# Reordering the vector and scalar work of one pipelined turn in a decoder layer: blends between the gatings, sums' reciprocal before unit 5's product, the quantised chunk normalised first

## The chip, the cores and the metric

The kernel runs on one core of a Trainium2 chip. The metric is the device time of one execution in microseconds (us). Before the change it is 1345.11 us, the median of three runs (1342.74 to 1347.43).

## The reference, cut to what matters

A decoder layer on x of 4 sequences x 512 tokens x 512 features, in three residual parts:

```python
x = x + attn(layernorm(x))      # RWKV-like: r, w, k, v, g from token-shifted blends, then a scan
x = x + xattn(layernorm(x))     # latent cross attention to 64 context rows, 16 heads, softmax
x = x + ffn(layernorm(x))       # absmax-quantised activations, ternary weights, Hadamard transform
# attn:  delta = shift(x) - x;  z = tanh((x + delta*mu_x) @ Wx1);  m_i = z_i @ Wx2_i
#        w = tanh((x + delta*m_w) @ Ww1) @ Ww2 + bw;  k = (x + delta*m_k) @ Wk;  v, r, g alike
#        S_t = S_(t-1) * exp(-exp(w_t)) + k_t v_t ;  o_t = r_t (S_(t-1) + bonus k_t v_t)
#        out = groupnorm(o) * silu(g) @ Wo
# ffn:   q = round(x * 128 / absmax(x));  h = silu(q @ Wgate) * (q @ Wup)
#        out = quantised(hadamard(h, 2048)) @ Wdown
```

The Hadamard transform over 2048 elements is done as four butterfly stages over the 16 blocks of 128 (on DVE) and a product with a 128x128 Hadamard matrix for each block (on PE, after a transposition).

## The kernel before, in words

The tokens are cut into eight chunks of 256 (four sequences, two halves h). Each chunk goes through three roles: "ahead" (normalisation, low-rank products, the five blends and projections), "scan" (the state scan over eight units, group norm, output product) and "back" (cross attention of the chunk scanned before, then the feed-forward part, in two tiles i = 0, 1 of 128 tokens). A turn works on up to three chunks at once, one in each role. `steps` (line 290) calls `turn` ten times: two turns that fill the pipeline, six full turns (a loop of three passes with two turns each) with all three roles, one without "ahead", and one with "back" alone. In full turns the flag `cross_now` is set: the cross attention of "back" runs beside the scan of "scan".

Every engine has its own `turn` function: PE (line 756), ACT (1115), DVE (1563), POOL (1784), and SP for the DMAs (384). Each is a fixed list, written out by hand; an engine executes its list strictly in order, and the engines meet only at semaphores. There is no planner.

What the change touches:

- **Normalisation on ACT.** `normalised` (943) computes (x - mean) * rstd for two tiles, one instruction each at line 946. The ahead chunk's goes into `xn`, which shares memory with the gate tile, so it first waits for POOL's gated products (`og_done`). The back chunk's goes into `xn2`; DVE takes its absolute maximum (`k_scales`, 1499, reduction at line 1502), ACT scales and rounds (`k_round`, 1059), DVE finishes the rounding (1513), and PE transposes (`k_quantized`, matmuls at line 690), behind the scan chunk's output product `f_out` (its matmuls have line 440 with `wp`).
- **The scan on DVE.** For each unit u of 0 to 7, `f_states` (1389) resets a column and runs four scans (line 1414); `f_outputs` (1421) multiplies by r (line 1430), and PE sums over heads (`f_reduce`, line 598). `f_scan` is one after the other. Between the units DVE takes the score maxima (`k_scores`, 1473) for ACT's exponentials (1041), and `k_sums` (1476, reciprocal at line 1479) inverts the softmax sums of one tile once ACT has finished that tile's exponentials. POOL (`k_attn`, line 1781) multiplies by it, and PE transposes the result (`k_attn_turned`, line 665).
- **Blends and gatings on DVE.** PE's list in this stage is: gate and up products for blocks 0 and 1, the low-rank product `f_low_rank`, gate and up for 2 and 3, the small products `mus` for w and k, then for v (line 538), the projections of w and k (line 440, 24 instructions in one row), `f_decay` (569), and then `k_hadamard` (transpositions at 715, products at 724), which begins only after butterfly stage 3 on DVE. DVE's part: `k_gated` (1523, silu times up, one instruction per block), `k_butterfly` (1537 add, 1538 subtract), `blend` (1369, the mu tile in PSUM times delta, two instructions), `add_x` for k (1352). POOL does `add_x` for w, v, r, g (1752). The banks are fixed: product `w1` takes the bank of mu k's first half, and `mus` for v takes the banks of mu w.

DVE's order in that stage before, in a full turn:

```python
k_gated(k, 0, range(0, 4)); k_butterfly(k, 0, 0)
blend(p, "w");              k_butterfly(k, 0, 1)
blend(p, "k"); add_x(p, "k")
k_butterfly(k, 0, 2);       blend(p, "v")
# moments and joined of the scanned chunk, then
k_butterfly(k, 0, 3)
```

Of the kernel before, what the change touches and what calls it, by code (L numbers as in the profile page):

```python
# [90 lines left out]
def decoder_layer(nc, x, ctx_t, ctx_roll, pack, pairs, ffn, out):  # L91
    COL, PACK_W = packing()
    ctx = ExitStack()
    with ctx:
# [10 lines left out]
        xin = [sb(f"xin{h}", [P, CT, D]) for h in range(2)]  # L105
# [794 lines left out]
        def _(act):  # L900
# [42 lines left out]
            def normalised(n, t, side, per, k, src, dst):  # L943
                act.wait_ge(s[f"nmr_{side}"], per * n + k + 1)
                for i in range(CT):
                    f(dst[:, i, :], src[:, i, :], ACT.Identity, bias=t.nmr[:, i:i + 1],  # L946
                      scale=t.rstd[:, i:i + 1]).then_inc(s[f"xn_{side}"], 1)
# [108 lines left out]
            def k_round(n):  # L1056
                act.wait_ge(s["small"], NSMALL * n + SMALL["qs"])
                for i in range(CT):
                    f(xn2[:, i, :], xn2[:, i, :], ACT.Identity, bias=magic, scale=qs[:, i:i + 1]).then_inc(s["qm_done"], 1)
# [55 lines left out]
            def turn(scan, back, ahead):  # L1115
                n, k, p = number(scan), number(back), number(ahead)
                fold_now, quantize_now = not scan and not back, scan and not back
                cross_now = scan and back
                cross_last = scan and not ahead
                if cross_now:  # L1120
                    k_turned(k)
                if scan:
                    f_bonus(n)
                if cross_now:
                    k_exp(k, SCORES[0:2])
                    load_v(k, back[0], 0)
                    k_exp(k, SCORES[2:4])
                    load_v(k, back[0], 1)
                    for i in range(CT):
                        k_attn_turned(k, i)  # L1130
                if quantize_now:
                    for pair in range(4, 7):
                        fold(pair)
                if scan:
                    f_square(n)
                if quantize_now:
                    fold(7)
                if ahead:
                    deviation(p, sf, "f", 1, 0)
                if scan:  # L1140
                    f_std(n)
                if scan:
                    f_affine(n)
                if back:
                    deviation(k, sk, "b", 2, 1)
                if ahead:
                    if scan:
                        act.wait_ge(s["og_done"], 2 * n + 2)
                    normalised(p, sf, "f", 1, 0, xin[ahead[1]], xn)
                if quantize_now:  # L1150
                    magnitudes(0)
                if fold_now:
                    act.wait_ge(s["zeroed"], 2)
                    fold(0)
                if back:
                    normalised(k, sk, "b", 2, 1, xs[:, back[1], :, :], xn2)
                    k_round(k)
                    k_quantized(k)
                if ahead:
                    f_turned(p)  # L1160
                if fold_now:
                    fold(1)
                if cross_last:
                    deviation(n, sk, "b", 2, 0)
                    normalised(n, sk, "b", 2, 0, xs[:, scan[1], :, :], cross(n).xn)
                if back:
                    k_silu(k, 0, range(0, 2))
                if cross_last:
                    k_turned(n)
                if ahead:  # L1170
                    f_tanh(p)
                if quantize_now:
                    magnitudes(1)
                if back:
                    k_silu(k, 0, range(2, 4))
                if cross_last:
                    k_exp(n, SCORES[0:3])
                if fold_now:
                    fold(2)
                if ahead:  # L1180
                    f_tanh_w(p)
                    f_projected(p, "k", kT)
                if fold_now:
                    fold(3)
                if back:
                    k_hadamard(k, 0)
                if cross_last:
                    k_exp(n, SCORES[3:4])
                if ahead:
                    f_decay(p)  # L1190
                if back:
                    k_silu(k, 1, range(0, 2))
                    k_round_y(k, 0)
                    k_silu(k, 1, range(2, 4))
                if scan and not cross_last:
                    deviation(n, sk, "b", 2, 0)
                    normalised(n, sk, "b", 2, 0, xs[:, scan[1], :, :], cross(n).xn)
                if ahead:
                    f_projected(p, "v", vT[:, 0:2, :], 0)
                if back:  # L1200
                    k_y_turned(k, 0)
                if cross_last:
                    for i in range(CT):
                        k_attn_turned(n, i)
                if ahead:
                    f_projected(p, "v", vT[:, 2:4, :], 1)
                if ahead and not back:
                    f_decayed(p)
                if quantize_now:
                    magnitudes(2)  # L1210
                if back:
                    k_hadamard(k, 1, p)
                if back:
                    k_round_y(k, 1)
                if ahead:
                    f_gate(p, 0)
                if back:
                    k_y_turned(k, 1)
                if ahead:
                    f_gate(p, 1)  # L1220
                if quantize_now:
                    act.wait_ge(s["wq_done"], 9)
# [5 lines left out]
        def _(ve):  # L1228
# [207 lines left out]
            def f_scan(n, b, h, units):  # L1436
                for u in units:
                    f_states(n, b, h, u)
                    f_outputs(n, h, u)
# [36 lines left out]
            def k_sums(n, i):  # L1476
                for k in range(2):
                    ve.wait_ge(*read_out("back", n, "sc", i, k))
                v.reciprocal(sm[:, i, :], sm[:, i, :]).then_inc(s["rc_done"], 1)
# [35 lines left out]
            def k_gated(n, i, parts):  # L1515
                for j in parts:
                    if i == 1 and j == 0:
                        ve.wait_ge(*filled("back", n, "hT", 0, 3))
                    ve.wait_ge(*read_out("back", n, "gate", i, j))
                    job = use("back", n, "up", i, j)  # L1520
                    ve.wait_ge(job.full, job.before + 1)
                    ps, free = job.bank, job.freed
                    v.tensor_tensor(hh[0][:, 512 * j:512 * j + 512], sl[:, j % 2, :], ps[:], ALU.mult).then_inc(free, 1)  # L1523

            def k_butterfly(n, i, k):


                width = P * (8 >> k)
                if k > 0:
                    ve.wait_ge(s["bfly"], n * (4 * CT) + 4 * i + k)  # L1530
                else:
                    ve.wait_ge(*read_out("back", n, "up", i, 3))
                    if i == 1:
                        ve.wait_ge(s["qb_done"], CT * n + 1)
                src = hh[k % 2].rearrange("p (g a t) -> p g a t", a=2, t=width)
                dst = hh[1 - k % 2].rearrange("p (g a t) -> p g a t", a=2, t=width)
                v.tensor_tensor(dst[:, :, 0, :], src[:, :, 0, :], src[:, :, 1, :], ALU.add)  # L1537
                v.tensor_tensor(dst[:, :, 1, :], src[:, :, 0, :], src[:, :, 1, :], ALU.subtract).then_inc(s["bfly"], 1)  # L1538
# [24 lines left out]
            def turn(scan, back, ahead):  # L1563
# [19 lines left out]
                if cross_now:  # L1583
                    k_scores(k, 0, 1)
                if scan:
                    f_scan(n, b, h, range(5, 6))
                if quantize_now:
                    fold(5)
                if cross_now:
                    k_scores(k, 1, 1)  # L1590
                    k_sums(k, 0)
                if scan:
                    f_scan(n, b, h, range(6, 7))
                if cross_now:
# [46 lines left out]
                if fold_now:  # L1641
                    fold(1)
                if back:
                    k_gated(k, 0, range(0, 4))
                    k_butterfly(k, 0, 0)
                if ahead:
                    blend(p, "w")
                if back:
                    k_butterfly(k, 0, 1)
                if ahead:  # L1650
                    blend(p, "k")
                    add_x(p, "k")
                if quantize_now:
# [2 lines left out]
                if fold_now:  # L1656
                    fold(2)
                if back:
                    k_butterfly(k, 0, 2)
                if ahead:  # L1660
                    blend(p, "v")
                if fold_now:
                    centre_values()
                if quantize_now:
# [269 lines left out]
```

## Time and profile before

| What | Value |
|---|---|
| Median of three runs | 1345.11 us |
| The profiled execution | 1344.74 us |
| Its span in the profile | 1342.9 us |
| PE busy | 1119.8 us (83%) |
| DVE busy | 885.6 us (66%) |
| ACT busy | 547.8 us (41%) |
| POOL busy | 319.9 us (24%) |
| Mean granted TensorE clock | 0.914 of full |

The profiled execution took 1.8 us more than its span, for what lies around it. PE is PE matmul work, PEld the weight loads that overlap it, DVE the vector engine, ACT the scalar engine, POOL GpSimd, SP the queue that issues DMAs. Full turns follow each other about every 137.7 us; the output product of the scan chunk begins at 476.16 us in the one that is read most closely below.

### The profile page before, as it was taken

The page shows a single profiled execution, that of the slowest core. Times are in us where ns is not written, and L with a number is a line of the kernel's source. Part 1 is how long each engine was busy: PE and PEld are TensorE (multiplying, and loading weights), DVE is VectorE, ACT ScalarE, POOL GpSimd, SP SyncE. Part 2 cuts the span into 40 slices and gives each one's busy share as a digit, 9 for nine tenths or more (in the row PEclk, how much of TensorE's full clock was granted, in tenths as well). Part 3 has the DMA queues.
Part 4 walks back from the last instruction along what each step waited for, and adds up shares of the span by engine and source line. Part 5 has one row for each costly group of instructions (what it writes and reads, how often), then busy time and mean ns, then how long its engine had stood idle before and what let it go on. Part 6 is the DMA issues. An engine that isn't in the chain of part 4 may idle for free.

```text
span 1342.9 us, 15397 instructions
## 1 busy us (share of the span) xinstructions
PE 1119.8 (83%) x5014; PEld 654.5 (49%) x5014; DVE 885.6 (66%) x1424; ACT 547.8 (41%) x1240; POOL 319.9 (24%) x200
## 2 busy tenths in 40 slices
PE   6998955847799889989898989898989898978665
PEld 3565423623466346734574457345734574444243
DVE  3357756687676857685778477857795688546363
ACT  2111243414354445444444545343534364444332
POOL 1014110243213411351225122511261116101000
PEclk9798976878999898989898989898999899989787
DMA  9586943633104310341025102610261016100000
GB/s 363 189 235 150 312 154 125 219 77 96 63 2 107 112 63 0 87 136 63 1 63 157 63 0 52 171 63 1 48 173 63 1 31 169 68 32 32 16 1 16
DMA packets 64569, 126.71 MB, mean 94 GB/s; under 512 B 6368, under 2 KB 39392, under 8 KB 60000
## 3 DMA queue, kind: packets, MB, share of 16 engines
q1 hardware_dynamic: 62464, 110.92, 27.9%
q10 hardware_dynamic: 2016, 14.68, 3.1%
q8 instruction: 46, 0.75, 0.2%
q14 instruction: 43, 0.35, 0.1%
HBM read 71.05 MB, written 20.97 MB: 69 GB/s over the span
## 4 chain that ended last, share of the span: by engine, by line
PE 49%; DVE 24%; ACT 9%; issue 8%; POOL 5%; DMA 3%; SPq 2%; DVEq 0%; ACTq 0%; POOLq 0%
PE bank L440 21%; PE bank L678 9%; PE bank L724 4%; POOL work L1761 3%; DVE work L1538 3%; DVE work L1537 3%; DVE work L1414 3%; PE bank L538 2%; ACT work L935 2%; PE bank L490 2%; ACT work L946 2%; DVE work L1369 2%; PE bank L715 2%; DVE st L1544 2%; PE bank L482 2%
## 5 line engine op out<-in xcount | busy, mean ns | idle before, releaser
L440 PE MATMUL bank<-work,wp 128*128 128x256 f32 (+2 forms) x960 | 238.2, 406 | 26.8 <-DVE work L1342 13.1
L440 PEld LDWEIGHTS bank<-work,wp 128*128 128x128 f32 (+2 forms) x960 | 179.4, 192 | 80.4 <-issue 40.5
L440 PE MATMUL bank<-wf,work 128*128 128x512 bf16 (+1 forms) x800 | 194.3, 397 | 11.9 <-issue 4.5
L1414 DVE TENSOR_TENSOR_SCAN work<-bank,work 128x256 f32<-128x256 f32 x248 | 165.9, 733 | 29.1 <-POOL work L1761 23.9
L1761 POOL TENSOR_TENSOR work<-work 128x1024 f32<-128x1024 f32 x62 | 148.6, 2401 | 147.4 <-DMA work<-work 147.3
L1752 POOL TENSOR_TENSOR work<-work 128x512 f32<-128x512 f32 x64 | 75.4, 1199 | 393.3 <-DVE work L1369 393.3
L440 PEld LDWEIGHTS bank<-wf,work 128*128 128x128 bf16 (+1 forms) x800 | 80.7, 104 | 117.4 <-issue 23.5
L678 PE MATMUL bank<-gv,work 128*128 128x512 f32 x256 | 125.3, 636 | 0.0
L440 PE MATMUL bank<-gv,work 128*128 128x512 f32 x256 | 117.6, 603 | 0.8 <-ACT work L1032 0.6
L1041 ACT ACTIVATE work<-bank,st 128x64 f32<-128x64 f32 x256 | 76.2, 328 | 96.3 <-DVE st L1473 96.3
L1544 DVE TENSOR_REDUCE st<-work 128x1 f32<-128x2048 f32 x16 | 36.6, 2286 | 81.2 <-ACT work L1091 81.2
L538 PE MATMUL bank<-zx,wp 32*128 32x256 f32 x320 | 72.8, 430 | 16.9 <-DVE work L1369 12.9
L1538 DVE TENSOR_TENSOR work<-work 128x1024 f32<-128x1024 f32 x64 | 84.9, 1327 | 0.0
L724 PE MATMUL bank<-wp,work 128*128 128x128 f32 x512 | 73.4, 294 | 13.8 <-ACT work L1085 13.8
L1537 DVE TENSOR_TENSOR work<-work 128x1024 f32<-128x1024 f32 x64 | 82.8, 1294 | 1.3
L678 PEld LDWEIGHTS bank<-gv,work 128*128 128x128 f32 x256 | 49.8, 205 | 62.3 <-issue 62.3
L1430 DVE TENSOR_TENSOR work<-work,bank 128x1024 f32<-128x1024 f32 x64 | 78.0, 1218 | 1.7
L598 PE MATMUL bank<-work,wp 128*32 128x256 f32 x512 | 45.2, 433 | 38.7 <-DVE work L1385 20.6
L1523 DVE TENSOR_TENSOR work<-work,bank 128x512 f32<-128x512 f32 x64 | 41.7, 681 | 52.9 <-ACT work L1076 41.3
L724 PEld LDWEIGHTS bank<-wp,work 128*128 128x128 f32 x512 | 66.6, 203 | 19.3 <-ACT work L1085 15.6
L440 PEld LDWEIGHTS bank<-gv,work 128*128 128x128 f32 x256 | 46.2, 189 | 59.5 <-issue 59.3
L440 PE MATMUL bank<-wp,work 128*128 128x512 f32 x128 | 59.2, 615 | 10.3 <-POOL work L1775 10.3
(145 smaller groups left out, 1542.5 us busy)
## 6 DMA issues: line engine op xcount, KB each, us to landing
work<-work SPq DMA_DIRECT2D x248, 128.0 KB, 2.4
gv<-g_scratch SPq DMA_DIRECT2D x16, 1024.0 KB, 7.6
wf<-in_pairs SPq DMA_DIRECT2D x8, 1792.0 KB, 9.2
gv<-v_scratch ACTq DMA_DIRECT2D x14, 1024.0 KB, 5.2
v_scratch<-wf SPq DMA_DIRECT2D x64, 128.0 KB, 2.8
g_scratch<-gv SPq DMA_DIRECT2D x8, 1024.0 KB, 11.0
work<-in_ffn SPq DMA_DIRECT2D x6, 1088.0 KB, 5.0
work<-in_ffn SPq DMA_DIRECT2D x3, 1920.0 KB, 7.0
```

The lines of the kernel that those rows point to most:

```text
L440: last = mm(dst, l, r, start=(n == 0), stop=(n == len(pairs_) - 1), **kw)
L538: last = mm(job.bank[:, C * a:C * a + C], wx2[r:r + RLO, k // 4, (2 * j + a) * P:(2 * j + a) * P + P], zx[r:r + RLO, k, :], start=True, st ...
L678: last = mm(job.bank[:], cross(n).aT[i][:, h, :], gv[:, h // 4, h % 4, :], start=(h == 0), stop=(h == 7))
L724: last = mm(ps[:, a * P:a * P + P], hT[:, j % 2, a * P:a * P + P], had, start=True, stop=True)
L1041: last = f(cross(n).et[i][:, XL * head:XL * head + XL], job.bank[:, XL * h:XL * h + XL], ACT.Exp, bias=mx[:, q, h:h + 1], accum_out=sm[:, ...
L1414: last = v.tensor_tensor_scan(S[:, vv, 1:C + 1], decay.bank[:, C * m:C * m + C], vrep(n, u)[:, vv, :], S[:, vv, 0:1], ALU.mult, ALU.add)
L1430: v.tensor_tensor(S[:, :, 0:C], S[:, :, 0:C], r.bank[:, C * m:C * m + C].unsqueeze(1).to_broadcast([P, 4, C]), ALU.mult).then_inc(s["rs_re ...
L1537: v.tensor_tensor(dst[:, :, 0, :], src[:, :, 0, :], src[:, :, 1, :], ALU.add)
L1538: v.tensor_tensor(dst[:, :, 1, :], src[:, :, 0, :], src[:, :, 1, :], ALU.subtract).then_inc(s["bfly"], 1)
L1544: small(n, v.tensor_reduce(yi, yy, AX.X, ALU.max, apply_absolute_value=True))
L1752: g.tensor_tensor(a, a, xT[:, 2 * j:2 * j + 2, 1:C + 1], ALU.add).then_inc(s["mixed"], 1)
L1761: g.tensor_tensor(kv, kv, kT[:, m, :].unsqueeze(1).to_broadcast([P, 4, C]), ALU.mult).then_inc(s["kv_ready"], 1)
```

## The change

PE's list, POOL's list and SP's list are as before. On ACT, where a turn has both "ahead" and "back", the back chunk is normalised first. On DVE, `k_sums` of tile 0 moves between states and outputs of unit 5, ahead of the last score maximum. And DVE takes only gatings 0 and 1 first, then the blends of w and k with k's addition, then gatings 2 and 3 and butterfly stage 0, the blend of v, and stages 1 and 2.

```diff
@@ ACT
                     if scan:
                         act.wait_ge(s["og_done"], 2 * n + 2)
-                    normalised(p, sf, "f", 1, 0, xin[ahead[1]], xn)
+                    if not back:
+                        normalised(p, sf, "f", 1, 0, xin[ahead[1]], xn)
...
                 if back:
                     normalised(k, sk, "b", 2, 1, xs[:, back[1], :, :], xn2)
+                if ahead and back:
+                    normalised(p, sf, "f", 1, 0, xin[ahead[1]], xn)
+                if back:
                     k_round(k)
                     k_quantized(k)
@@ DVE, scan
                 if scan:
-                    f_scan(n, b, h, range(5, 6))
+                    f_states(n, b, h, 5)
+                if cross_now:
+                    k_sums(k, 0)
+                if scan:
+                    f_outputs(n, h, 5)
...
                     k_scores(k, 1, 1)
-                    k_sums(k, 0)
@@ DVE, blends
                 if back:
-                    k_gated(k, 0, range(0, 4))
-                    k_butterfly(k, 0, 0)
+                    k_gated(k, 0, range(0, 2))
                 if ahead:
                     blend(p, "w")
-                if back:
-                    k_butterfly(k, 0, 1)
-                if ahead:
                     blend(p, "k")
                     add_x(p, "k")
...
                 if back:
+                    k_gated(k, 0, range(2, 4))
+                    k_butterfly(k, 0, 0)
+                if ahead:
+                    blend(p, "v")
+                if back:
+                    k_butterfly(k, 0, 1)
                     k_butterfly(k, 0, 2)
-                if ahead:
-                    blend(p, "v")
```

The omitted lines of the last hunk are steps of the filling turns. Only the six full turns have the blends and the normalisations in another order; the reciprocal moves in those six and in the turn after them.

## Rows read from the trace of the kernel before

**Rows 1.** The page: shares of the chain that ended last, by engine.
```profile
PE 49%; DVE 24%; ACT 9%; issue 8%; POOL 5%; DMA 3%; SPq 2%; DVEq 0%; ACTq 0%; POOLq 0%
```

**Rows 2.** The chain in order of time, one full turn: start, us, what.
```profile
478.32 2.22 ACT work L946 x3
...
503.76 2.03 DVE work L1538
```

**Rows 3.** Timeline around the normalisations: start, us, engine, line, operation, idle before it.
```profile
476.16 7.15 PE L440 MATMUL bank<-wp,work 128*128 128x512 f32 x16 [0.84 <-POOL work L1775]
...
477.62 1.50 ACT L946 ACTIVATE work<-xin,st 128x512 f32<-128x512 f32 x2
...
477.94 0.16 DVE L1327 SCALAR_TENSOR_TENSOR st<-st 128x2 f32<-128x2 f32 x1
...
479.03 1.50 ACT L946 ACTIVATE work<-xs,st 128x512 f32<-128x512 f32 x2
...
480.56 1.22 DVE L1502 TENSOR_REDUCE st<-work 128x2 f32<-128x1024 f32 x1 [2.46 <-ACT work L946]
...
484.50 0.61 PE L690 MATMUL bank<-identb,work 128*128 128x128 bf16 x8 [1.20 <-DVE work L1513]
```

**Rows 4.** Timeline of units 5 and 6 of a scan.
```profile
584.33 2.68 DVE L1414 TENSOR_TENSOR_SCAN work<-bank,work 128x256 f32<-128x256 f32 x4
...
586.42 0.24 ACT L1041 ACTIVATION_READ_ACCUMULATOR work<-bank,st 128x1 f32 x1
...
588.78 0.24 DVE L1479 RECIPROCAL st<-st 128x16 f32<-128x16 f32 x1
...
591.13 1.96 PE L665 MATMUL bank<-wp,work 128*128 128x128 f32 x8 [2.17 <-POOL work L1781]
...
591.86 1.22 DVE L1430 TENSOR_TENSOR work<-work,bank 128x1024 f32<-128x1024 f32 x1
...
593.13 1.08 PE L598 MATMUL bank<-work,wp 128*32 128x256 f32 x8
```

**Rows 5.** Timeline from the first gatings to the end of the first Hadamard step.
```profile
496.85 0.69 DVE L1523 TENSOR_TENSOR work<-work,bank 128x512 f32<-128x512 f32 x1 [5.42 <-ACT work L1076]
...
497.70 2.00 PE L538 MATMUL bank<-zx,wp 32*128 32x256 f32 x16
497.83 0.69 DVE L1523 TENSOR_TENSOR work<-work,bank 128x512 f32<-128x512 f32 x1 [0.29 <-PE bank L440]
...
500.83 1.28 DVE L1369 TENSOR_TENSOR work<-bank,work 128x512 f32<-128x512 f32 x2
...
501.59 3.12 POOL L1752 TENSOR_TENSOR work<-work 128x512 f32<-128x512 f32 x2 [12.82 <-DVE work L1369]
...
506.54 7.88 PE L440 MATMUL bank<-work,wp 128*64 128x256 f32 x24 [1.20 <-DVE work L1369]
...
516.04 1.09 PE L715 MATMUL bank<-wp,work 128*128 128x128 f32 x8 [0.75 <-DVE work L1538]
...
522.94 2.29 DVE L1544 TENSOR_REDUCE st<-work 128x1 f32<-128x2048 f32 x1 [6.96 <-ACT work L1091]
```

**Rows 6.** Timeline of the last turn's two Hadamard steps.
```profile
1288.47 1.97 PE L715 MATMUL bank<-wp,work 128*128 128x128 f32 x8 [10.43 <-DVE work L1538]
...
1297.05 2.29 DVE L1544 TENSOR_REDUCE st<-work 128x1 f32<-128x2048 f32 x1 [8.64 <-ACT work L1091]
...
1314.26 1.97 PE L715 MATMUL bank<-wp,work 128*128 128x128 f32 x8 [4.29 <-DVE work L1538]
...
1323.57 2.29 DVE L1544 TENSOR_REDUCE st<-work 128x1 f32<-128x2048 f32 x1 [8.70 <-ACT work L1091]
```

**Rows 7.** Windows: stretch, length, busy time by engine, PEclk (granted clock), DMA share, GB/s.
```profile
488.00:492.00 4.00, 3.47 (x17) 2.08 (x15) 3.44 (x6) 1.71 (x3) 0.77 (x1) 1.00 0.00 0
502.00:506.00 4.00, 3.34 (x8) 2.05 (x7) 4.00 (x4) 0.00 (x0) 2.71 (x2) 0.50 0.00 0
1288.00:1292.00 4.00, 3.53 (x16) 3.30 (x17) 0.41 (x1) 1.19 (x2) 0.00 (x0) 0.50 0.00 0
```

More of the change, by code:

```diff
@@ L1658, in turn @@
                 if back:
-                    k_butterfly(k, 0, 2)
+                    k_gated(k, 0, range(2, 4))
+                    k_butterfly(k, 0, 0)
                 if ahead:
                     blend(p, "v")
+                if back:
+                    k_butterfly(k, 0, 1)
+                    k_butterfly(k, 0, 2)
                 if fold_now:
```

## The prediction, made before the changed kernel ran

> **What bounds the kernel now.** I read the page first: PE carries half of the chain that ended last, DVE a quarter [rows 1]. So in most stages PE sets the pace, and what is worth something lies where PE stands still for another engine. The chain in order of time shows where: in each of the six full turns it passes over ACT's normalisations, and later over DVE's butterflies up to the first Hadamard transposition [rows 2]. The timeline of one full turn then gives the three places that the change touches: PE waits 1.20 us for DVE's rounding ahead of line 690 [rows 3]; it waits for attention weights and for scan products near 590 us [rows 4]; and it has little to do from 499.7 to 516.04 us, because the Hadamard step needs the last butterfly while DVE works almost without a gap from 496.85 us on [rows 5]. The other five full turns repeat these rows within some tenths of a microsecond, so each term is worked out for this turn and taken six times.
>
> **Part 1, ACT normalises the back chunk first.** ACT begins the ahead chunk's two tiles at 477.62 us. The back chunk's constants are ready when line 1327 ends, at 477.94 + 0.16 = 478.10 us, and its tiles begin only at 479.03, behind the other pair [rows 3]. In the new order they begin at about 478.14: 0.89 us earlier. The reduction at line 1502 follows them directly, so it ends at 480.89 instead of 481.78. The displaced pair runs from about 479.55 (the pairs start 1.41 apart) and ends near 481.05, and a few small DVE operations stand between the reduction and ACT's rounding, so it hides there; if it didn't, the price would be under 0.2 us. The rounding reaches PE at 483.61 instead of 484.50. PE's output product ends at 476.16 + 7.15 = 483.31 [rows 3], so the whole 0.89 is time in which PE stood; 0.3 of the wait stays. The transposition of the ahead chunk, behind it in PE's list, has its input at 481.05 and doesn't wait. The chain of copies, the delta on POOL and the blend ahead of the low-rank product hang on this point, and shift with it. Sum: -0.89 x 6 = **-5.3 us**. The bounds are -1.20 x 6 (the whole wait) and 0.
>
> **Part 2, the reciprocal ahead of unit 5's product.** Unit 5's scans end at 584.33 + 2.68 = 587.01 us, ACT's last sum of tile 0 at 586.42 + 0.24 = 586.66 [rows 4]. So the moved reciprocal does not wait, but with only 0.35 us to spare; behind it on DVE stand the product of unit 5 and the last maximum, and both slip by its 0.24. It now runs 1.74 us earlier than at 588.78, and POOL's product and PE's transposition (591.13) could come that much earlier. But PE's next item is the sum of unit 6, which needs DVE's product: 591.86 + 1.22 = 593.08, and PE starts it at 593.13 [rows 4]. DVE runs its scans back to back there, and its work up to that point is the same in another order. The wait moves from before the transposition to behind it. I take 0, with bounds -0.3 and +0.4 a turn (the slip of 0.24 twice over, or the tenths that PE would gain). Unit 5's sum on PE comes 0.24 later into a wait.
>
> **Part 3, the blends between the gatings.** Here the new order leaves DVE idle. The products for w and k run on PE from 497.70 to 499.70, 16 instructions at 0.125 each. PE's list is unchanged, so they don't come sooner. The first half of w is complete after six, at 498.45, its second half after fourteen, at 499.45. With 0.2 us for the hand-over (an estimate between the 0.06 and 0.29 that such steps take here) the first blend starts at 498.65. Before the change DVE started gating 2 at 496.85 [rows 5]; now gating 2, 3 and the beginning of stage 0 no longer fill the time between 496.85 and 498.65. Before, DVE needed from 496.85 to 515.98 (0.06 ahead of line 715), less the one gap of 0.29: 18.84 us of work [rows 5]. The same work from 498.65, with a gap of 0.27 before the second half of w, ends at 517.76. The Hadamard step starts **1.78 us later** in each turn.
>
> What of this work changes its own length? A butterfly stage that shares its time with POOL's additions took from 500.83 + 1.28 = 502.11 to 503.76 + 2.03 = 505.79, so 3.68, against 500.83 - 498.52 = 2.31 for the stage before it [rows 2, 5]: 1.37 for the overlap. In the new order w's additions lie beside blend k, and v's additions, which lay beside statistics before, lie beside stage 1. The overlap changes its victim, and I keep 1.37. The bounds: -1.37 (no overlap left) and +1.2 (k's two additions are hit as well). The Trainium skill (SBUF — State Buffer, section "Who interferes with whom") says that a DVE instruction with two SBUF inputs contends with GpSimd's reads, and one with at most one does not. By that rule the blend of k goes free, and the additions of k and stage 1 do not; the sum stays as it is, with a tenth or two more for the additions. The slowed stage agrees with it.
>
> What does PE do with blends that come earlier? The projections of w and k can start when POOL has added w and the first half of k is read, about 501.8 instead of 506.54. The 24 instructions of this row, which take between half and all of their 7.88 us, are then done between 505.8 and 509.7, `f_decay` (four more) about 1 us later, and the next item in PE's list is the Hadamard step at 517.8. They were hidden under DVE before; finishing them earlier saves nothing. But a quiet PE loses its clock. At 502 to 506 us, after PE had stood for most of the time since 499.70, the granted clock was 0.50 of full (1.2 GHz), where it was 1.00 (2.4 GHz) at 488 to 492 [rows 7]. Before, PE then worked from 506.54 on, through the 7.88 us of projections, and had only 0.75 us of idle ahead of line 715, which ran its eight in 1.09. Now it stands for some 9 us (7 to 11) directly ahead of the Hadamard step. The rows for that case are in the last turn: after 10.43 and 4.29 us of idle the eight took 1.97 each time, the clock was 0.50, and from their start to line 1544 it took 8.58 and 9.31 us, against 522.94 - 516.04 = 6.90 [rows 5 to 7]. The price is 1.68 and 2.41, and I take the mean, **2.05 a turn**. The bounds are 0 (the clock holds) and 3.5 (half of some 7 us, if the low clock lasts over the Hadamard step into the products behind it). The Trainium skill (TensorE: Matmul & The Clock Gate, section "What's actually happening") says that the throttled state is the default and activity releases it; it speaks against this change, and the 0.50 rows agree.
>
> Everything behind the Hadamard step follows it on PE, which runs almost without idle for the rest of the turn, so nothing there absorbs the delay. Sum of part 3: (1.78 + 2.05) x 6 = **+23.0 us**. All of this is for full turns; in the other four the order of blends and gatings is as before.
>
> **The sum.** -5.3 + 0 + 23.0 = +17.7 us. The profiled execution had 1344.74 us, 0.4 under the median of the runs, so 1362.4 against it and 1362.8 against the median; I say 1362.5.
>
> **The rivals.**
> 1. *The clock holds.* If the clock stays full over the 9 us, or comes back at once, part 3 costs 1.78 only: 1344.7 - 5.3 + 10.7 = 1350. For it: the projections now run at a time of full clock, with more activity just before the stop. Against it: both rows of the last turn. 12%.
> 2. *The low clock lasts longer.* At 3.5 a turn: 1344.7 + 6 x (3.5 + 1.78 - 0.89) = 1371. For it: the Hadamard step on PE is itself broken by waits for ACT. 15%.
> 3. *Faster: the overlap goes.* POOL's additions of w fall beside a blend that they don't slow, and those of v would have to leave stage 1 alone too; then DVE saves 1.37 a turn, the last butterfly comes 0.41 later instead of 1.78, and with a clock that holds the turn is worth 0.41 - 0.89 = -0.48: 1341.8. It decides where delay and clock together cost less than the 0.89 of part 1. For it: statistics beside POOL's additions weren't slowed. Against it: stage 1 was slowed, and it is the one that follows blend v now. 10%.
> 4. *The delay of DVE does not reach the turn's end*, or parts 1 and 3 cancel for another reason: 1345. Against it: PE's near full use behind the Hadamard step. 8%.
>
> My forecast (low clock in the Hadamard step, DVE late by 1.78) gets 55%.
>
> **How the numbers follow.** About 0.3% (4 us) is what a measurement of this kernel can tell from no change. Slower by more than that: forecast, rivals 1 and 2, 0.82. Within it: most of rival 4 and part of 3, 0.09. Faster: 0.09. The range reaches over rival 1 below and to rival 2 above: 1347 to 1371, leaving out the two faster or equal cases.
>
> **What would show each step.** Right: line 690 begins with about 0.3 us of idle ahead of it; the reciprocal stands directly behind unit 5's scans, with line 665 earlier and idle time ahead of unit 6's line 598; DVE idle by some 7 us ahead of the first line 1369 of a full turn; line 715 with an idle time of about 9 us ahead, its eight at 1.97 instead of 1.09. Wrong: a last butterfly that ends as early as before, a granted clock near 1.00 at the first Hadamard step, or a turn length under 138 us. The prediction fails if the idle PE time ahead of the Hadamard step was not what the end hangs on.

## The result and the profile after

The changed kernel takes 1361.97 us (median of four runs, 1361.68 to 1362.63) against 1346.27 for the kernel before in the same session: ratio 1.0121, 95% interval 1.0100 to 1.0143. By the ratio that is 16.3 us slower (13.5 to 19.3) than 1346.27. The forecast was 1362.5. The profiled execution took 1361.68 us with a span of 1359.9, 16.9 more than before (unrounded).

The rows of the changed kernel that answer to those shown ahead of the prediction come from the same full turn. Where the Python file has new lines ahead, a line number is a few higher: DVE's product of the scan is now line 1434, the blend 1373, the gating 1527, the butterfly 1541 and 1542, the reduction behind the Hadamard step 1548.

The page's chain by engine, answering to [rows 1]:

```profile
PE 50%; DVE 28%; issue 9%; ACT 8%; DMA 2%; POOL 1%; SPq 1%; DVEq 0%; ACTq 0%; POOLq 0%
```

DVE's share rose from 24% to 28%, and POOL's fell from 5% to 1%.

The timeline around the normalisations (start, us, engine, line; the idle time before it in brackets), answering to [rows 3]:

```profile
481.15 0.16 DVE L1331 SCALAR_TENSOR_TENSOR st<-st 128x2 f32<-128x2 f32 x1
...
481.40 1.52 ACT L946 ACTIVATE work<-xs,st 128x512 f32<-128x512 f32 x2 [0.49 <-DVE st L1331]
...
482.83 1.51 ACT L946 ACTIVATE work<-xin,st 128x512 f32<-128x512 f32 x2
...
482.95 1.22 DVE L1506 TENSOR_REDUCE st<-work 128x2 f32<-128x1024 f32 x1 [1.65 <-ACT work L946]
...
486.90 0.61 PE L690 MATMUL bank<-identb,work 128*128 128x128 bf16 x8 [0.40 <-DVE work L1517]
```

`xs` now comes ahead of `xin`, ACT waits for the constants and not for the other pair, and PE's wait ahead of line 690 is 0.40 us instead of 1.20.

The timeline from the first blend to the end of the Hadamard step, answering to [rows 5]:

```profile
501.26 0.69 DVE L1373 TENSOR_TENSOR work<-bank,work 128x512 f32<-128x512 f32 x1 [7.42 <-PE bank L538]
...
502.03 2.14 POOL L1759 TENSOR_TENSOR work<-work 128x512 f32<-128x512 f32 x2 [10.86 <-DVE work L1373]
502.12 1.89 DVE L1373 TENSOR_TENSOR work<-bank,work 128x512 f32<-128x512 f32 x3 [0.17 <-PE bank L538]
503.93 1.39 DVE L1356 TENSOR_TENSOR work<-work 128x512 f32<-128x512 f32 x2
...
504.23 7.23 PE L440 MATMUL bank<-work,wp 128*64 128x256 f32 x24 [0.23 <-POOL work L1759]
...
511.30 1.03 PE L569 MATMUL bank<-wt,wp 128*128 128x256 f32 x4
...
511.69 2.11 DVE L1542 TENSOR_TENSOR work<-work 128x1024 f32<-128x1024 f32 x1
...
520.33 1.97 PE L715 MATMUL bank<-wp,work 128*128 128x128 f32 x8 [8.00 <-DVE work L1542]
...
528.96 2.29 DVE L1548 TENSOR_REDUCE st<-work 128x1 f32<-128x2048 f32 x1 [8.68 <-ACT work L1091]
```

Two things are to be seen. DVE stands for 7.42 us ahead of the blend of w. And PE, done with `f_decay` at 512.33, stands for 8.00 us ahead of the Hadamard step, whose first eight transpositions then take 1.97 us instead of 1.09. The granted clock of these stretches, answering to [rows 7] (the seventh figure, after POOL's, is the clock):

```profile
496.00:500.00 4.00, 4.00 (x19) 1.60 (x17) 0.00 (x0) 3.02 (x7) 0.00 (x0) 1.00 0.00 0
504.00:508.00 4.00, 3.77 (x9) 1.87 (x10) 3.96 (x7) 0.18 (x1) 0.17 (x1) 0.57 0.00 0
520.00:524.00 4.00, 3.67 (x16) 3.37 (x17) 0.27 (x1) 1.19 (x2) 0.00 (x0) 0.50 0.02 4
524.00:528.00 4.00, 4.00 (x33) 3.96 (x32) 0.00 (x0) 2.88 (x5) 0.00 (x0) 0.89 0.00 0
```

The scan in the same pass, units 5 and 6, answering to [rows 4]:

```profile
592.80 0.23 DVE L1483 RECIPROCAL st<-st 128x16 f32<-128x16 f32 x1
592.94 1.20 DVE L1434 TENSOR_TENSOR work<-work,bank 128x1024 f32<-128x1024 f32 x1
...
595.13 1.09 PE L665 MATMUL bank<-wp,work 128*128 128x128 f32 x8 [0.30 <-POOL work L1788]
...
597.62 1.22 DVE L1434 TENSOR_TENSOR work<-work,bank 128x1024 f32<-128x1024 f32 x1
...
598.89 0.64 PE L598 MATMUL bank<-work,wp 128*32 128x256 f32 x8 [2.67 <-DVE work L1434]
```

The reciprocal stands ahead of the product; PE's wait ahead of line 665 fell from 2.17 to 0.30 us, and a wait of 2.67 us appeared ahead of the next line 598, where there was none.

To follow the time through a turn, I cut each of the six full turns at six events, and take the mean of the six. The events: ACT's copy behind line 690 (q), the first line 715 (h), the first reduction behind the Hadamard step (y), the second one (y2), the scan's first line 598 on PE (s), the first line 665 (a), line 619 (p), and the next q. Each column is a difference of starts in the timelines, in the mean of the six (us):

| kernel | q to h | h to y | y to y2 | y2 to s | s to a | a to p | p to q | turn |
|---|---|---|---|---|---|---|---|---|
| before | 30.91 | 6.90 | 28.99 | 14.78 | 23.83 | 17.61 | 14.02 | 137.04 |
| changed | 32.80 | 8.77 | 29.00 | 14.75 | 21.91 | 18.96 | 13.33 | 139.50 |
| part 1 alone | 30.91 | 6.90 | 29.01 | 14.83 | 23.83 | 17.34 | 13.32 | 136.14 |
| part 2 alone | 30.91 | 6.90 | 28.99 | 14.79 | 21.94 | 19.45 | 14.01 | 136.99 |
| part 3 alone | 32.79 | 8.77 | 28.97 | 14.77 | 23.79 | 18.31 | 14.02 | 141.43 |
| parts 1 and 2 | 30.91 | 6.90 | 28.99 | 14.75 | 21.92 | 19.17 | 13.32 | 135.97 |
| gatings first | 31.52 | 8.65 | 28.97 | 14.76 | 21.93 | 18.64 | 13.32 | 137.79 |
| Hadamard fill | 32.79 | 7.28 | 28.97 | 14.77 | 22.40 | 19.37 | 13.32 | 138.91 |
| statistics later | 30.33 | 6.87 | 28.99 | 14.79 | 21.88 | 19.30 | 13.32 | 135.49 |
| all, fill | 29.92 | 7.17 | 28.98 | 14.75 | 22.62 | 18.48 | 13.32 | 135.24 |
| all, no fill | 30.17 | 8.78 | 28.97 | 14.76 | 21.92 | 19.81 | 13.32 | 137.74 |
| scan fill | 30.91 | 6.91 | 28.97 | 14.78 | 22.29 | 17.91 | 13.32 | 135.08 |
| both | 30.28 | 6.89 | 28.97 | 14.82 | 22.53 | 17.65 | 13.32 | 134.46 |

From before to changed a turn grew by 2.46 us, 14.8 for six. The remaining 2.1 of the span's 16.9 lie outside of these stretches: the first q came 1.3 later (346.94 against 348.25), although ahead of it only part 1, which shortens it by 0.8, and the reciprocal of one scan are changed, and the end behind the last full turn took 0.8 more. So some 3.0 us come from stretches in which the change should cost nothing. The two columns from y to s are the same in every kernel to within 0.1: PE stands there for only 1.1 to 1.7 us of some 44 in the kernels before and changed, and a delay of the Hadamard step passes through undiminished.

### The profile page after: what moved, and what is told of

It is laid out like the page before. It is cut to its first block, busy times and chain, and to the rows that moved or that the text cites. A ratio compares the mean times of both kernels' runs of the same rounds, so it can differ in the third digit from the quotient of the medians.

```text
span 1359.9 us, 15368 instructions
## 1 busy us (share of the span) xinstructions
PE 1113.4 (82%) x4982; PEld 657.6 (48%) x5014; DVE 884.8 (65%) x1424; ACT 548.8 (40%) x1240; POOL 320.2 (24%) x200
## 4 chain that ended last, share of the span: by engine, by line
PE 50%; DVE 28%; issue 9%; ACT 8%; DMA 2%; POOL 1%; SPq 1%; DVEq 0%; ACTq 0%; POOLq 0%
PE bank L440 22%; PE bank L678 8%; DVE work L1418 6%; PE bank L724 5%; DVE work L1542 3%; PE bank L538 3%; PE bank L715 2%; DVE work L1541 2%; ACT work L935 2%; PE bank L490 2%; DVE work L1434 2%; DVE st L1548 2%; PE bank L482 2%; PE bank L598 1%; DVE st L1311 1%
## 5 line engine op out<-in xcount | busy, mean ns | idle before, releaser
L440 PE MATMUL bank<-work,wp 128*128 128x256 f32 (+2 forms) x960 | 231.7, 398 | 15.8 <-DVE work L1346 13.1
L440 PEld LDWEIGHTS bank<-work,wp 128*128 128x128 f32 (+2 forms) x960 | 175.3, 187 | 65.2 <-issue 22.0
L440 PE MATMUL bank<-wf,work 128*128 128x512 bf16 (+1 forms) x768 | 189.2, 400 | 16.5 <-issue 6.6
L715 PE MATMUL bank<-wp,work 128*128 128x128 f32 x256 | 47.0, 330 | 66.3 <-DVE work L1542 66.2
L1373 DVE TENSOR_TENSOR work<-bank,work 128x512 f32<-128x512 f32 x80 | 52.4, 687 | 69.7 <-PE bank L538 66.9
L724 PE MATMUL bank<-wp,work 128*128 128x128 f32 x512 | 79.4, 310 | 11.9 <-ACT work L1085 11.9
L1085 ACT ACTIVATE work<-bank 128x512 f32<-128x512 f32 x64 | 37.4, 600 | 123.5 <-PE bank L715 123.5
L724 PEld LDWEIGHTS bank<-wp,work 128*128 128x128 f32 x512 | 72.4, 218 | 17.9 <-ACT work L1085 15.6
```

Source lines behind the costliest of these rows:

```text
L440: last = mm(dst, l, r, start=(n == 0), stop=(n == len(pairs_) - 1), **kw)
L715: last = nc.tensor.transpose(ps[:, a * P:a * P + P], hh[0][:, (4 * j + a) * P:(4 * j + a) * P + P], ident)
L724: last = mm(ps[:, a * P:a * P + P], hT[:, j % 2, a * P:a * P + P], had, start=True, stop=True)
```

## The experiments

### Each part alone

**Part 1 alone** is the kernel before with only the hunk on ACT.

> Only ACT's order is changed (the back chunk is normalised first). My theory: PE's wait ahead of line 690 falls from 1.20 to about 0.36 us in each of six full turns, all of it on the path: -0.84 x 6 = -5 us against the kernel before. Rival: PE's time is given back at the scans, where DVE and POOL set the pace: 0.

Measured: 1339.15 us against 1347.33, ratio 0.9932 (0.9907 to 0.9956), 9.2 us faster. The rows of line 690 in one of its turns, and in the turn table, agree with the mechanism:

```profile
621.57 0.61 PE L690 MATMUL bank<-identb,work 128*128 128x128 bf16 x8 [0.33 <-DVE work L1517]
```

The turn became 0.90 us shorter, 5.4 for six; from p to q the first five are 0.80 to 0.87 shorter, and a to p is 0.27 shorter in the mean (the sixth turn's p to q lies in the turn behind the loop, where nothing is changed). The time of the runs says somewhat more (at least 5.9 by the interval). The direction and the mechanism are shown; the last 0.5 to 4 us are not accounted for by the one profiled execution.

**Part 2 alone** is the kernel before with only the reciprocal moved.

> Only the reciprocal is moved ahead of unit 5's product. Theory A, as in the prediction: the wait moves from before the transposition at line 665 to behind it, the turn keeps its length: 0 (within 2 us). Theory B, from the changed kernel's trace: from the first line 598 of a turn to line 619 it was 0.6 us shorter in the mean of six turns, with more variation than that: -3.5 us.

Measured: 1347.67 us against 1347.33, ratio 1.0001 (0.9991 to 1.0010), so nothing to within 1.4 us. Theory A holds. Its timeline shows the wait that changed its place:

```profile
727.71 1.09 PE L665 MATMUL bank<-wp,work 128*128 128x128 f32 x8 [0.30 <-POOL work L1784]
...
730.22 1.22 DVE L1430 TENSOR_TENSOR work<-work,bank 128x1024 f32<-128x1024 f32 x1
...
731.49 0.64 PE L598 MATMUL bank<-work,wp 128*32 128x256 f32 x8 [2.69 <-DVE work L1430]
...
732.06 5.40 PE L678 MATMUL bank<-gv,work 128*128 128x512 f32 x8
```

The table puts it in one line: s to a is 1.89 us shorter, a to p 1.84 longer. PE starts unit 6's sum 0.05 after DVE's product ends (731.44), exactly as before the change [rows 4].

**Part 3 alone** is the changed kernel with the other two hunks undone.

> Only DVE's blends and gatings are reordered. My theory: the Hadamard step starts 1.9 us later and takes 1.9 us longer at the low clock in each of six turns: +22 us, so about 1367. Rival: the low clock of that step is repaid at the scans of the same turn (the turn's length rose by 2.0 in the changed kernel where the terms sum to 2.9): +14 to +17.

Measured: 1374.92 against 1347.33, ratio 1.0198 (1.0178 to 1.0219), 26.7 us slower. In one of its turns:

```profile
667.41 1.97 PE L715 MATMUL bank<-wp,work 128*128 128x128 f32 x8 [9.59 <-DVE work L1538]
...
676.71 2.29 DVE L1544 TENSOR_REDUCE st<-work 128x1 f32<-128x2048 f32 x1 [9.36 <-ACT work L1091]
```

The step starts 1.88 us later and takes 1.87 more; a to p adds 0.70. The low clock is not repaid at the scans in this kernel, so that rival falls here. Part 3 carries the whole loss, and more of it than the prediction (+23.0) and the expectation (+22) gave it.

**Parts 1 and 2** together, DVE's blends as before:

> ACT's order and the reciprocal, DVE's blends as before. If the parts are independent, the sum of the two alone: -5 us by theory A, -8.5 by theory B.

Measured: 1341.47 against 1347.33, ratio 0.9954 (0.9938 to 0.9970), 6.2 us faster: theory A. It and part 3 alone add up to +20.5, and the change as a whole is +16.3; the intervals (13.5 to 19.3 for the whole) overlap, so the runs leave open whether the parts add up. In the profiled turns the difference of the sums (5 us for six turns) sits between s and p, where PE waits for the scans and the clock drops. That stretch was between 39.6 and 43.4 us in single turns of all kernels here. Its mean granted clock was 0.92 in all six turns of part 3 alone, and 0.96 in five and 1.00 in one of parts 1 and 2; the changed kernel, which has both, had 0.96 in four and 1.00 in two.

### Delay and clock, taken apart

**Gatings first.** All four gatings go ahead of the blend of w, so that DVE works while it waits; stage 0 of the butterflies stays behind k's addition, and PE's early projections and its stop stay too. All experiments from here on have parts 1 and 2.

```diff
-                    k_gated(k, 0, range(0, 2))
+                    k_gated(k, 0, range(0, 4))
                 if ahead:
                     blend(p, "w")
...
-                    k_gated(k, 0, range(2, 4))
                     k_butterfly(k, 0, 0)
```

> The changed kernel with all four gatings ahead of the blend of w; butterfly stage 0 stays behind the blends of w and k. This refills DVE's idle time but leaves PE its early projections and its stop. If the delay of DVE and the low clock are two causes, the Hadamard step starts about 1.3 us earlier than in the changed kernel (two gatings of 0.65) and still runs at 1.2 GHz: -8 us against the changed kernel, about 1354. If the delay alone did the harm and the low clock is repaid elsewhere, it comes within 3 us of parts 1 and 2 alone.

Measured: 1350.54 against 1346.37, ratio 1.0031 (1.0013 to 1.0050): 4.2 slower than before, so 12 less than the change, where 8 less was expected, and 10 more than parts 1 and 2 alone. The step starts 1.28 us earlier than in the changed kernel, as expected, and still at the low clock:

```profile
654.78 1.97 PE L715 MATMUL bank<-wp,work 128*128 128x128 f32 x8 [7.05 <-DVE work L1542]
...
663.64 2.29 DVE L1548 TENSOR_REDUCE st<-work 128x1 f32<-128x2048 f32 x1 [8.92 <-ACT work L1091]
```

So these are two causes. Against parts 1 and 2 alone the turn is 1.82 us longer: 1.75 from h to y (8.65 against 6.90, the clock), 0.61 for a later start, and 0.53 less from a to p. Six times that is 10.9, and 10.4 was measured.

**Hadamard fill.** The changed kernel, with eight products of constants on PE ahead of the step:

```diff
-            def k_hadamard(n, i):
+            def k_hadamard(n, i, fill=0):
 
+                if fill:
+                    job = use("back", n, "hT", i, 0)
+                    pe.wait_ge(job.freed, job.before)
+                    for _ in range(fill):
+                        mm(job.bank[:], ident, wg[:, 0, :], start=True, stop=True)
                 pe.wait_ge(s["bfly"], n * (4 * CT) + 4 * i + 4)
...
-                    k_hadamard(k, 0)
+                    k_hadamard(k, 0, 8 if ahead else 0)
```

> The changed kernel with eight products of constants (128x128 by 128x512, 0.9 us each) on PE ahead of the first Hadamard step of a full turn, into a bank that the step overwrites. They keep PE busy while it waits for DVE. Clock theory: line 715 takes 1.09 again, line 724 follows at 2.4 GHz, and 1.9 us a turn come back: -11 us against the changed kernel. Rival, the clock's cost is repaid at the scans: 0 to -3 us.

Measured: 1356.83, ratio 1.0068 (1.0040 to 1.0095): 9.2 slower than before, 7 less than the change. Line 712 is the fill here, 720 and 729 are the old 715 and 724:

```profile
662.21 1.09 PE L720 MATMUL bank<-wp,work 128*128 128x128 f32 x8 [1.16 <-DVE work L1547]
...
669.11 2.29 DVE L1553 TENSOR_REDUCE st<-work 128x1 f32<-128x2048 f32 x1 [6.96 <-ACT work L1096]
...
800.05 1.97 PE L720 MATMUL bank<-wp,work 128*128 128x128 f32 x8 [2.69 <-DVE work L1547]
```

And the windows of the first of these two turns:

```profile
658.00:662.00 4.00, 3.05 (x8) 1.01 (x6) 3.93 (x10) 0.00 (x0) 0.00 (x0) 1.00 0.00 0
662.00:666.00 4.00, 3.47 (x29) 3.24 (x30) 0.15 (x1) 2.17 (x4) 0.00 (x0) 1.00 0.01 2
```

With work that serves nothing, the same step with the same delay starts at full clock and takes 6.90 us, in four of six turns. In the other two the fill ended 2.7 us before the step, and the clock had fallen again. The mean is 7.28, 1.49 less than in the changed kernel. The turn became only 0.59 shorter in the profiled execution, because s to p took 0.9 more: its mean granted clock was 0.88 to 0.92 in five of the turns, where the changed kernel had 0.96 to 1.00. That execution (1360.32 us) was the slowest of the kernel's five. The measured 7 us lie between the expectation (11) and its rival (0 to 3): the clock's price at the step is real, and in this execution part of it is lost again in the scans.

### Towards a faster kernel

**Statistics later.** Parts 1 and 2, with DVE's statistics of the scanned chunk behind butterfly stage 3.

```diff
+                if back:
+                    k_butterfly(k, 0, 3)
                 if scan and not cross_last:
                     for i in range(CT):
                         ve.wait_ge(*read_out("front", n, "wo", i))
                     moments(sk, "b", xs[:, h, :, :], range(CT))
                     joined(n, sk, "b", 2, 0)
-                if back:
-                    k_butterfly(k, 0, 3)
```

> Parts 1 and 2, with DVE's statistics of the scanned chunk (2.05 us) moved behind butterfly stage 3. DVE is done with the stage 2.05 us earlier, but PE was done only 0.75 us (up to 1.7) before the Hadamard step in the kernel before, its projections running at the low clock: -0.75 to -1.7 a turn, -5 to -10 us against parts 1 and 2 alone. If DVE alone set that start: -12.

Measured: 1335.28, ratio 0.9934 (0.9912 to 0.9956), 8.9 faster than before, about 3 more than parts 1 and 2 alone. It is short of the expected 5 to 10. The step starts 0.58 us earlier a turn. In three of the six turns PE itself now arrives last, as here:

```profile
778.37 1.03 PE L569 MATMUL bank<-wt,wp 128*128 128x256 f32 x4
...
779.23 1.04 PE L715 MATMUL bank<-wp,work 128*128 128x128 f32 x8
```

Line 715 has no wait in this row, and 0.12 to 0.71 us in the other three turns. DVE could have come 2 us earlier; close behind it stood PE's own projections, which begin at the low clock.

**All, with and without the fill.** Four gatings, the blends of w and k, the butterflies, the statistics last; once with six products of constants ahead of the step, once without.

> All four gatings first, blends of w and k, then the butterflies, the statistics behind stage 3, and six products of constants on PE ahead of the Hadamard step; ACT's order and the reciprocal as in the change. The Hadamard step should start 1.6 us earlier relative to line 690 than in the kernel before and at 2.4 GHz: 6 x (1.6 + 0.84) = -15 us against the kernel before, about 1331. If the filling products delay PE instead, line 715 starts without idle ahead of it and the gain is smaller.

> The version with all four gatings first and the statistics behind stage 3, without the six products ahead of the Hadamard step. Clock theory: the step starts about 0.3 us earlier than with them and runs at the low clock, +1.8 us a turn: 1334 + 9 = 1343. If the fill bought nothing: 1332 to 1336.

Measured: with the fill 1334.47, ratio 0.9921 (0.9895 to 0.9947), 10.6 faster than before; without it 1344.42, ratio 1.0001 (0.9973 to 1.0029). The two kernels differ in six idle products a turn, and their ratios by 0.8%, some 10 us; their intervals don't overlap. With the fill:

```profile
513.10 1.09 PE L720 MATMUL bank<-wp,work 128*128 128x128 f32 x8 [0.19 <-DVE work L1547]
```

and without it:

```profile
518.63 1.97 PE L715 MATMUL bank<-wp,work 128*128 128x128 f32 x8 [5.31 <-DVE work L1542]
```

In the profiled turns 1.61 of it lies from h to y (8.78 against 7.17). This is the cleanest test of the clock. An order of DVE that brings the step 0.74 us forward (30.17 against 30.91) is worth nothing where it also gives PE a stop of some 5 us (4.3 to 6.6). The expected 1331 was missed by 3: the step came 0.99 earlier instead of 1.6, and in one of the six turns the clock fell after the step had begun. Its first eight transpositions took 1.09 us, and the step 8.54. The stop ahead of it was 1.49 us, the same as in two turns where the clock stayed full. Without the fill 1343 was expected and 1344.4 measured, but the step began 0.25 later than with the fill and not 0.3 earlier.

**Scan fill.** Parts 1 and 2, with two products of constants ahead of unit 5's sum and two ahead of unit 6's; then the same with the statistics behind stage 3.

```diff
                 if scan:
-                    f_reduce(n, range(4, 6))
+                    f_reduce(n, range(4, 5))
+                if cross_now:
+                    filler(("at", 0, 0), k, 2)
+                if scan:
+                    f_reduce(n, range(5, 6))
...
                     k_attn_turned(k, 0)
+                    filler(("at", 1, 0), k, 2)
                 if scan:
                     f_reduce(n, range(6, 7))
```

> Parts 1 and 2, with four products of constants on PE where it waits for DVE in the scan: two (1.8 us) ahead of unit 5's sum, two ahead of unit 6's. Clock theory: what is left between the first transposition at line 665 and line 619 (16.6 to 19.4 us) depends on the low clock that these waits bring; it falls to about 16.6 in each turn, 2.5 a turn against parts 1 and 2 alone, -15 us, and line 678's first eight take 3.6 instead of 4 to 6 us. Rival, the waits bind, not the clock: 0, or slower by what the four products push ahead of them.

> The same four products with the statistics behind butterfly stage 3 as well. Clock theory: the gains add, -9 for parts 1, 2 and the statistics and -15 for the clock: about 1322. Rival: as with the statistics alone, about 1337.

Measured: 1334.58, ratio 0.9919 (0.9893 to 0.9945), with the scan fill, and 1328.62, ratio 0.9890 (0.9850 to 0.9930), with the statistics too: **14.8 us faster than the kernel before** (9 to 20 by the interval), the lowest median of all kernels here, though its interval overlaps those of the next best. The expected 1322 was missed by 6.6. Against parts 1 and 2 alone the scan fill brought 5 us, a third of what the clock theory gave it. Line 678 with parts 1 and 2, and (as line 684) with the fill:

```profile
729.14 5.40 PE L678 MATMUL bank<-gv,work 128*128 128x512 f32 x8
```

```profile
592.04 0.64 PE L598 MATMUL bank<-work,wp 128*32 128x256 f32 x8 [1.02 <-DVE work L1445]
...
592.61 3.70 PE L684 MATMUL bank<-gv,work 128*128 128x512 f32 x8
...
596.85 0.64 PE L598 MATMUL bank<-work,wp 128*32 128x256 f32 x8 [0.54 <-DVE work L1445]
```

The products did take full speed, and the mean granted clock from s to p was 1.00 in all six turns. But the next line 598 then waited 0.54 us for DVE, which had been hidden behind the slow clock. So a to p fell by 1.26 and not by 2.5, and s to a rose by 0.37. One turn of parts 1 and 2 shows the same without any fill. There the clock happened to stay full:

```profile
1001.87 3.70 PE L678 MATMUL bank<-gv,work 128*128 128x512 f32 x8
...
1006.14 0.64 PE L598 MATMUL bank<-work,wp 128*32 128x256 f32 x8 [0.56 <-DVE work L1434]
```

From s to p this turn took 39.86 us, against 40.93 in the first and the third turn of the same kernel. So of the 1.70 us that the matmuls gain, the turn keeps 1.07.

## Why the prediction was right, and where its steps were off

The time (1361.97 for 1362.5), the sign and the two causes came out as forecast. The match to 0.5 us is partly luck: the forecast added 17.7 us to the profiled 1344.7, and measured were 16.3 us on a median that had itself moved to 1346.3. By its steps:

- **Part 1 (-0.89 a turn).** Measured in the changed kernel: PE's wait fell from 1.20 to between 0.32 and 0.40, and p to q from 14.16 to 13.33 in the first five turns, so 0.83. ACT began 0.09 us after the constants were ready (481.31 to 481.40), and not 0.04, which is most of the difference. The displaced pair was hidden.
- **Part 2 (0).** Confirmed alone at 0.0 us. The reciprocal did not wait in any of the kernels.
- **Part 3, delay (+1.78).** Measured +1.89. The first blend came 1.16 us after the start of line 538 (501.26 - 500.10), to 0.95 forecast. The prediction took the first half of w as complete 0.75 us after that start; in the trace the instruction that completes it ends 1.12 us after it, and the hand-over took 0.04 and not 0.2. k's additions took 1.39 instead of 1.28 us beside POOL, and butterfly stage 1 was hit by the overlap as stage 1 had been before. The Trainium skill (SBUF — State Buffer, section "Who interferes with whom") puts this on two SBUF inputs; the blend of k (1373, one input from PSUM) ran beside POOL at its usual length (three in 1.89 us), the additions and the butterfly, with two, did not.
- **Part 3, clock (+2.05).** Measured +1.87, between 1.39 and 2.42 in the six turns. The last turn's two Hadamard steps were the right rows to price it.
- **A detail that missed.** The prediction left the early projections between half of 7.88 us and all of it, and its rival 1 had them at full clock. They took 7.23 us for 24, and the clock was 0.57 at 504 to 508. It cost nothing, as they are hidden. PE's stop was 8.0 us in this turn and 8.0 to 9.6 in the six, to some 9 forecast.
- **What happened behind the terms.** The terms as measured give (1.89 + 1.87 - 0.83) x 6 = 17.6. Five of the six gains of part 1 lie inside the turns of the table, so these should show 3.76 x 6 - 0.83 x 5 = 18.4; they show 14.8, as s to p was 0.57 shorter a turn (3.4 for six). The sum has no term for this. The granted clock goes with it. In the kernel before, the mean clock of that stretch was 0.92 in five turns and 0.96 in the sixth; in the changed kernel it was 0.96 in four and 1.00 in two. The first and the third turn of the changed kernel, from s to p:

```profile
433.25:474.19 40.94, 36.70 (x158) 15.59 (x157) 33.64 (x63) 16.75 (x76) 17.98 (x9) 0.96 0.45 132
712.93:752.80 39.87, 35.06 (x157) 15.00 (x156) 33.64 (x63) 16.75 (x76) 17.98 (x9) 1.00 0.47 135
```

DVE, ACT and POOL are busy for the same time in both, PE for 1.64 us less at full clock, and the stretch is 1.07 shorter. In the kernel before the same two turns took 42.23 and 40.88. Why the clock fell there for less time was not tested by itself. Part 2 alone shows that the moved reciprocal by itself gains nothing, and part 3 alone has that stretch 0.66 longer, at 0.92 in every turn. When the clock falls and returns inside these waits may change with every shift of a turn; that is argued and not shown. Ahead of and behind the full turns some 3.0 us came in, where the change should cost nothing. That the sum came so close to the profiled time owes something to these two, which nearly cancelled, and that was luck.

Rival 1 (the clock holds) is excluded by the rows and by the Hadamard fill. Rival 2 (a cost of 3.5) is excluded in size. Rival 3 (the overlap goes) did not happen: 511.69 has the same 2.11 us as before. Rival 4 is excluded by the columns y to s and by the time itself, though 0.57 us a turn did come back behind them, between s and p.

Open is why part 1 alone gained more in the runs than its profiled turns show, and whether the 4 us between the whole and the sum of its parts are more than the spread of the runs. The profile of one execution can't settle it: the stretch up to the first q, in which the kernels differ only by part 1's 0.8 us, one moved reciprocal and, in two of them, the scan fill of one turn, took between 342 and 351 us.

## What to carry to other kernels

Before an engine's list is reordered so that a producer is served sooner, look at which instruction it then waits for: work put behind a wait that nobody has shortened is lost time, here 1.9 us a turn. Finishing a matmul stage early is worth nothing if the next one waits for the same engine as before, and it can cost as much again, because the stop moves directly ahead of work that the end hangs on. Where such a stop can't be closed with useful work, a few products of constants that end just before the next real one can pay: 10 us between two otherwise equal kernels here.

## What the runs showed of the hardware

- The first Hadamard step of a full turn (48 instructions on PE, from h to y) takes 6.8 to 6.9 us where PE stood for at most 1.7 us ahead of it, with one exception. After a stop of 4.3 to 10.4 us it takes 8.0 to 9.4 us, the steps of the last turn included. In the turn shown the granted clock is 0.50 (1.2 GHz) in its first 4 us and 0.89 in the mean of the next 4, so it returns to 2.4 GHz within the step. A stop of 2.7 us behind the fill was enough in two of six turns; one of 1.1 to 1.4 in the other four was not. The exception is one turn of the kernel "all, fill": after a stop of 1.49 us the clock fell inside the step (0.70 in the mean of 1051 to 1055 us), which took 8.54 us. So the length of the stop alone does not decide. The Trainium skill (TensorE: Matmul & The Clock Gate, section "What's actually happening") has the low state as the default from which activity leads out; the runs agree, and they show that the activity need not serve anything.
- How much a low clock costs depends on who is next. In the Hadamard step it cost 1.87 us a turn in full; in the scan, bringing line 678 from 5.40 to 3.70 us gave back 1.07 between turns of one kernel, and 0.9 a turn in the mean with the scan fill, as DVE was close behind.
